# Fifty-six slots instead of sixty-four per group of rows in a two-layer graph kernel

## The chip, the cores and the metric

The kernel runs on one core of a Trainium2 chip. A core has five engines with their own instruction streams: TensorE (PE), VectorE (DVE), ScalarE (ACT), GpSimd (POOL) and SyncE (SP, which here only issues transfers), and 16 DMA engines. The metric is the device time of one execution in microseconds (us). All times ahead of the prediction are of the kernel before the change.

## The reference

There are 8192 nodes with 64 features each (`x`), and a dense 8192 x 8192 matrix `adj` of zeros and ones, in which about one entry in 4096 is one. Two layers follow each other:

```
h  = relu(layernorm(x))
# layer 0: attention along the edges
h0 = lorentz_linear(h, W, b);  q = lorentz_linear(h0, Wq, bq);  k = lorentz_linear(h0, Wk, bk)
att     = adj * sigmoid((2 + 2 * (qm @ k.T)) / att_scale + att_bias)   # qm: q, first column negated
support = att @ h0
x = x + support / sqrt(max(|inner(support)|, 1e-8))
# layer 1: graph convolution
h  = relu(layernorm(x));  A = adj + I;  d = rsqrt(rowsum(A))
out = (d A d) @ (h @ W1 + b1)
x = x + leaky_relu(batchnorm(out))
```

Only the entries of `adj` that are one matter to `att @ h0` and to `A @ ...`.

## The kernel before, in words

The kernel turns the dense matrix into lists of columns and then gathers the rows that it needs.

**Compressing the matrix.** `adj` is read in blocks of 128 rows by 1024 columns (512 KB), 512 of them, into a ring of 16 slots (`adj_ring`). Sixteen blocks, 2048 rows, make a section; eight sections side by side make a supertile, and there are four supertiles. SyncE issues the block loads and, before it reuses a slot, waits for the two engines that read a block: DVE, which compares it with one (L833), and ACT, which sums its absolute values as a check (L579). PE packs each group of 16 rows into one partition (L659): the key of a column is a bit pattern of the 16 rows, above the column's number. DVE reads a finished section with MAX8 into `candidates` (L780, L783). When a supertile is complete, DVE **compacts** it in rounds: MAX8, FIND_INDEX8 and MATCH_REPLACE8 over 512 candidates (L792 to L794) take the eight greatest keys of each group out. After eight rounds each of the 128 groups has `SLOTS` = 64 slots. The rounds are dealt out over the steps of the next supertile's first section, one per block from step `EB` = 4 on; those of the last supertile follow the stream. `TURN_SLOTS` (the step at which PE turns the slots) and the step at which DVE builds the columns and the bit mask (L808 to L819) follow from the number of rounds. PE turns two groups at a time into one column of indices (L640, L641): group 2c in partitions 0 to 63, group 2c+1 in partitions 64 to 127. A **pair** of groups is thus one column of `slot_columns` and 32 columns of `slot_mask`.

If a group has as many occupied columns as it has slots (`over`, L796), or the counted ones differ from the summed ones, a flag sends both layers to a dense path (`Dense`).

**Layer 0 beside the stream.** The hidden vectors and the keys are computed during the first supertile and written to a table in HBM of 128 floats a row. From then on the work goes in 32 **batches** of 256 rows, eight pairs each. POOL gathers eight times 128 table rows of 512 bytes by an indirect DMA (L902). PE turns the gathered keys, eight blocks of 128 x 64, with the helper `turn`: the first by a plain matmul with the identity (L286), the other seven by `transpose` (L288); `pe_first` calls it at step 13 of a section. ACT copies the turned keys out of PSUM (L336, step 14), PE multiplies them with the queries (L317, step 15), ACT applies the sigmoid (L341), DVE masks (L350), and PE sums the gathered rows (L326, L328). DVE, ACT and PE then carry the 256 rows to the table of layer 1 (class `Nodes`, L387, L390, L397, L439). All of it is written into the same instruction streams as the work on the blocks, step by step, one batch per section. Each engine works through its stream in the order written, so a wait in a batch's step holds up the blocks that follow it on that engine. The last eight batches (24 to 31) run after the stream, with four gather buffers in place of two.

**Layer 1.** POOL gathers from the second table, 256 times 128 rows of 256 bytes (L1100), two buffers of eight gathers deep. PE multiplies with the mask (L1130), DVE adds up (L1173 to L1190). Batch statistics, the last elementwise work (L1235 to L1247) and the stores end the kernel.

Of the kernel before, what the change touches and what calls it, by code (L numbers as in the profile page):

```python
# [19 lines left out]
P = 128  # L20
# [14 lines left out]
SLOTS = 64  # L35
# [4 lines left out]
PB = 8  # L40
# [29 lines left out]
def host_constants(n):  # L70
# [3 lines left out]
    f = np.zeros((P, P + P + 2 * SLOTS), np.float32)  # L74
    f[:, 0:P] = np.eye(P)
    f[:, P:2 * P] = 1.0
    for c in range(SLOTS):
        f[2 * c, 2 * P + c] = 1.0
        f[2 * c + 1, 2 * P + SLOTS + c] = 1.0
# [6 lines left out]
    for p in range(P):  # L86
        h = p // SLOTS
        i[p, h * GR:(h + 1) * GR] = 2 ** np.arange(GR)
# [5 lines left out]
def graph_layers(nc, x, adj, W0, b0, scale0, Wq, bq, scale_q, Wk, bk, scale_k, att_bias, att_scale,  # L94
# [8 lines left out]
    PAIRS = 64  # L103
# [12 lines left out]
    with ExitStack() as ctx:  # L116
# [59 lines left out]
        cf = sb("const_f_sb", [P, 2 * P + 2 * SLOTS])  # L176
# [19 lines left out]
        sel_even = cf[:, 2 * P:2 * P + SLOTS]  # L196
        sel_odd = cf[:, 2 * P + SLOTS:2 * P + 2 * SLOTS]
# [123 lines left out]
        def pe_second(pe, i, b, odd):  # L321
            if i == 2:
                pe.wait_ge(S["attm_ready"], b + 1)
                for t in range(PB):
                    q, r = 32 * (t % 4), t // 4
                    pe.matmul(work[q:q + 32, 512 + r * D:512 + (r + 1) * D], attm[:, t * 32:(t + 1) * 32],  # L326
                              rows_gathered(b, odd)[:, t, D:2 * D], start=True, stop=True, tile_position=(0, q))
                    ins = pe.matmul(work[q:q + 32, 512 + TB * D + r:512 + TB * D + r + 1],  # L328
                                    mstat[:, 0, t * 32:(t + 1) * 32], ones[:, 0:1],
# [3 lines left out]
        def act_first(act, i, b, place=work):  # L333
            if i == 14:
                act.wait_ge(S["keys_turned"], b + 1)
                act.activation(keyT[:], place[0:D, :], ACT.Copy).then_inc(S["keys_copied"], 1)  # L336

        def act_second(act, i, b, place=work):
            if i == 0:
                act.wait_ge(S["scores_ready"], b + 1)  # L340
                act.activation(att[:], place[:, 0:PB * 32], ACT.Sigmoid, bias=att_s[:, 1:2],  # L341
                               scale=att_s[:, 0:1]).then_inc(S["att_ready"], 1)

        def dve_second(dve, i, b, dst):
            if i == 0:
                then(V.tensor_copy(mstat[:, 0, :], mask[:, bass.ds(b * (PB * 32), PB * 32)]))
            if i == 1:
                dve.wait_ge(S["att_ready"], b + 1)

                V.tensor_tensor(attm[:], att[:], mstat[:, 0, :], ALU.mult).then_inc(S["attm_ready"], 1)  # L350
# [135 lines left out]
        with nc.Block() as block:  # L486
# [116 lines left out]
            def _(pe):  # L603
# [31 lines left out]
                def turn_slots(t):  # L635

                    pe.wait_ge(S["slots_ready"], t + 1)
                    for j, src in enumerate((colpad, bitpad)):
                        o = slot_ps[:, j * PAIRS:(j + 1) * PAIRS]
# [52 lines left out]
            def _(dve):  # L692
# [92 lines left out]
                def compact_step(i, t):  # L785
# [20 lines left out]
                    if i == TURN_SLOTS + 1:  # L806
                        dve.wait_ge(S["slots_turned"], t + 1)
                        V.tensor_copy(biti[:], slot_ps[:, PAIRS:2 * PAIRS])  # L808

                        V.tensor_copy(columns[:, bass.ds(t * PAIRS, PAIRS)], slot_ps[:, 0:PAIRS])\  # L810
                            .then_inc(S["columns_ready"], 1)
                        dve.wait_ge(S["columns_ready"], t + 1)
                    if i in (TURN_SLOTS + 1, TURN_SLOTS + 2):
                        h = i - TURN_SLOTS - 1
                        then(V.tensor_tensor(
                            bits.rearrange("p (c r) -> p c r", r=32),
# [474 lines left out]
```

## Time and profile before

The two runs shown took 1369.95 and 1374.4 us, a median of 1372.18. The profiled execution has a span of 1372.0 us from its first to its last instruction; the page shows nothing around it.

| | us |
|---|---|
| span of the profiled execution | 1372.0 |
| PE busy / weight loads | 692.0 / 343.5 |
| DVE busy | 791.7 |
| ACT busy | 761.2 |
| POOL busy | 535.2 |
| compacting instructions L792, L793, L794, 32 each | 22.0, 21.9, 21.6 |
| gathers of layer 0 (224 and 32) | 249.6 and 30.8 |
| gathers of layer 1 (256) | 243.1 |

Busy time counts the instructions of an engine in one execution; it doesn't say whether anybody waited for them. The granted clock is that of PE: 0.5 is 1.2 GHz and 1.0 is 2.4 GHz; its mean over the span is 0.63. A group of the trace is named by line, engine, operation and by its output and inputs. What follows an arrow in brackets is what ended the engine's idle time before the instruction. An fp32 matmul shows as two records, a transpose as one.

### The profile page before, as it was taken

To read this page: it belongs to the slowest core of one execution; us is meant where nothing else is said; L and a number is where in the kernel's file an instruction comes from. 1 tells how busy PE (TensorE), PEld (TensorE's weight loads), DVE (VectorE), ACT (ScalarE), POOL (GpSimd) and SP (SyncE) were. 2 spreads that over 40 slices of the span, in tenths; PEclk is the share of its full clock that TensorE was granted. 3 is DMA by queue.
4 is the path that set the end of the run, shared out by engine and by line. 5 is a ranking of instruction groups with operands and counts; after the bars stand their busy time and mean duration, and the time that the engine had idled before them with its cause. 6 is when DMAs were issued, how large, how long until landed. Compare 5 with 4: busy or idle time off the path is not lost. (4 is left out here: it accounts for less than half of the span.)

```text
span 1372.0 us, 18046 instructions
## 1 busy us (share of the span) xinstructions
PE 692.0 (50%) x4159; PEld 343.5 (25%) x4159; DVE 791.7 (58%) x2204; ACT 761.2 (55%) x1362; POOL 535.2 (39%) x523
## 2 busy tenths in 40 slices
PE   3667667567777476877476777367710000000000
PEld 1333333222323132323133332155500000000000
DVE  4787687967676977677886767732431111111118
ACT  4888898588989488998669898322310000000000
POOL 0000000063352054343053425067337777777773
PEclk9788877577656577666576665555555555555555
DMA  9999889799999699999689996012111111111112
GB/s 308 392 388 346 310 309 330 246 360 371 387 370 384 199 329 373 378 375 374 236 294 379 364 388 253 6 47 52 38 21 27 27 26 25 26 27 26 25 26 61
DMA packets 119069, 305.40 MB, mean 223 GB/s; under 512 B 35046, under 2 KB 45158, under 8 KB 119014
## 3 DMA queue, kind: packets, MB, share of 16 engines
q1 hardware_dynamic: 85670, 273.30, 54.5%
q0 software_dynamic: 16384, 25.20, 7.3%
q10 hardware_dynamic: 16960, 6.29, 1.7%
q8 instruction: 19, 0.31, 0.1%
q14 instruction: 36, 0.29, 0.1%
HBM read 296.34 MB, written 8.39 MB: 222 GB/s over the span
## 5 line engine op out<-in xcount | busy, mean ns | idle before, releaser
L579 ACT ACTIVATE adj_abs<-adj_ring 128x1024 bf16<-128x1024 f32 x512 | 533.0, 1044 | 7.7 <-DVE chunk_q_rows L773 4.7
L659 PE MATMUL packed_ones<-adj_is_one,const_b_sb 128*128 128x512 bf16 x1024 | 399.3, 519 | 247.9 <-DVE adj_is_one L833 247.5
L902 POOL DMA_INDIRECT gathered<-key_and_h_table,slot_columns x224 | 249.6, 1114 | 687.3 <-DMA key_and_h_table<-gathered 276.5
L833 DVE TENSOR_SCALAR adj_is_one<-adj_ring 128x1024 bf16<-128x1024 f32 x512 | 335.6, 700 | 11.3 <-PE packed_ones L659 5.7
L1100 POOL DMA_INDIRECT gathered<-y_table,slot_columns x256 | 243.1, 950 | 115.0 <-issue 115.0
L659 PEld LDWEIGHTS packed_ones<-adj_is_one,const_b_sb 128*128 128x128 bf16 x1024 | 100.2, 116 | 473.2 <-DVE adj_is_one L833 412.7
L1155 ACT ACTIVATE batch_mask<-slot_mask 128x256 f32 (+1 forms) x32 | 13.2, 416 | 302.3 <-PE work L1130 294.8
L1130 PE MATMUL work<-gathered,batch_mask 128*32 128x64 f32 x512 | 20.9, 313 | 310.4 <-DMA gathered<-y_table,slot_columns 310.4
L1173 DVE TENSOR_TENSOR batch_centred<-work,y_rows 128x128 f32<-128x128 f32 x32 | 9.3, 292 | 263.5 <-PE work L1130 263.5
L579 ACT ACTIVATION_READ_ACCUMULATOR adj_abs<-adj_ring (+1 forms) x512 | 97.0, 190 | 0.0
L1130 PEld LDWEIGHTS work<-gathered,batch_mask 128*32 128x32 f32 x512 | 13.8, 158 | 317.6 <-issue 291.8
L350 DVE TENSOR_TENSOR attention_masked<-attention,batch_mask 128x256 f32<-128x256 f32 x32 | 13.6, 425 | 99.7 <-ACT attention L341 99.6
L780 DVE MAX8 best_of_subsections<-packed_ones 128x8 f32<-128x128 f32 x256 | 53.7, 282 | 0.0
L317 PE MATMUL work<-q_transposed,chunk_transposed 64*128 (+1 forms) x384 | 48.8, 279 | 7.6 <-ACT chunk_transposed L336 7.6
L336 ACT ACTIVATE chunk_transposed<-work 64x1024 f32<-64x1024 f32 x24 | 24.4, 1018 | 49.4 <-PE work L288 49.4
L317 PEld LDWEIGHTS work<-q_transposed,chunk_transposed 64*128 64x128 f32 x384 | 46.2, 193 | 19.4 <-issue 14.8
L387 ACT ACT_TABLE_LOAD x28 | 35.9, 1283 | 3.9 <-DVE y_rows L439 3.4
L390 ACT ACTIVATE batch_stats<-batch_stats,ln_eps 128x2 f32<-128x2 f32 x24 | 7.1, 296 | 53.6 <-DVE batch_stats L431 53.6
L341 ACT ACT_TABLE_LOAD x28 | 35.9, 1283 | 0.5
L288 PE MATMUL work<-const_f_sb,gathered 128*64 128x128 f32 x224 | 35.6, 307 | 0.0
L902 POOL DMA_INDIRECT adj_ring<-key_and_h_table,slot_columns x32 | 30.8, 961 | 9.8 <-issue 9.8
L439 DVE TENSOR_TENSOR y_rows<-side_work,inv_sqrt_degree 128x128 f32 (+1 forms) x24 | 7.0, 291 | 46.9 <-PE side_work L379 46.9
(234 smaller groups left out, 1012.7 us busy)
## 6 DMA issues: line engine op xcount, KB each, us to landing
adj_ring<-in_adj SPq DMA_DIRECT2D x512, 512.0 KB, 5.9
key_and_h_table<-gathered ACTq DMA_DIRECT2D x8, 512.0 KB, 9.2
gathered<-y_table,slot_columns POOLq DMA_INDIRECT x256, 2.5
gathered<-key_and_h_table,slot_columns POOLq DMA_INDIRECT x224, 2.5
out<-x_rows SPq DMA_DIRECT2D x8, 256.0 KB, 2.6
y_table<-y_rows ACTq DMA_DIRECT2D x24, 64.0 KB
adj_ring<-key_and_h_table,slot_columns POOLq DMA_INDIRECT x32
y_table<-y_rows ACTq DMA_DIRECT2D x4, 128.0 KB
```

The costliest lines, as they stand in the source:

```text
L288: ins = pe.transpose(dst[0:D, t * P:(t + 1) * P], src(t), ident)
L317: ins = pe.matmul(place[:, t * 32:(t + 1) * 32], keyT[:, t * P:(t + 1) * P], qT[:, bass.ds(b * (PB * 32) + t * 32, 32)], start=True, stop= ...
L336: act.activation(keyT[:], place[0:D, :], ACT.Copy).then_inc(S["keys_copied"], 1)
L341: act.activation(att[:], place[:, 0:PB * 32], ACT.Sigmoid, bias=att_s[:, 1:2], scale=att_s[:, 0:1]).then_inc(S["att_ready"], 1)
L387: act.activation(st[:, 1, :], st[:, 0, :], ACT.Sqrt).then_inc(S["norm_root"], 1)
L579: act.activation(absb[:, i % 2, :], ring[:, slot, :], ACT.Abs, accum_out=rowsum[:, bass.ds(16 * n + i, 1)]).then_inc(row_summed, 1)
L659: ins = pe.matmul(key_ps[odd][:, cols], cb[:, 120 - 8 * i:248 - 8 * i], eqb[:, i % EB, cols], start=False, stop=(i == 15))
L780: ins = V.max(best[:, odd, 8 * u:8 * u + 8], key_ps[odd][:, SUB * u:SUB * (u + 1)])
L833: V.tensor_scalar(eqb[:, e, :], ring[:, slot, :], 1.0, None, ALU.is_equal)\
L902: nc.gpsimd.indirect_dma_start(into[:, q, :], None, table[:, :], bass.IndirectOffsetOnAxis(column, 0))\
L1100: nc.gpsimd.indirect_dma_start(ygat[:, b % 2, q, :], None, ytable[:, :], bass.IndirectOffsetOnAxis(column, 0))\
L1130: ins = pe.matmul(work[q:q + 32, 512 * odd + r * D:512 * odd + (r + 1) * D], mstat[:, odd, t * 32:(t + 1) * 32], ygat[:, odd, t, :], start ...
```

## The change

A group gets 56 slots in place of 64. Two groups fill 112 partitions (`USED`) of a pair's column; the number of pairs stays 64 per supertile. Compaction takes seven rounds. What follows the rounds moves one step forward. Every gather has 112 rows. The products, the mask, the sigmoid and the copy of the turned keys work on 112 partitions or, where the slots lie along the free axis, on 112 of each 128 columns. The keys are turned by eight plain matmuls in place of a call of `turn`. The core of the diff, without the constants' renamings and the mask's and layer 1's further `0:USED` slices:

```diff
-SLOTS = 64
+SLOTS = 56
+PAIRS = 64
+USED = 2 * SLOTS
...
@@ pe_first
-                turn(pe, lambda t: rows[:, t, 0:D], b, None, "keys_turned", PB, place)
+                for t in range(PB):
+                    ins = pe.matmul(place[0:D, t * P:t * P + USED], rows[0:USED, t, 0:D], ident[0:USED, 0:USED],
+                                    start=True, stop=True)
+                ins.then_inc(S["keys_turned"], 1)
...
-                    ins = pe.matmul(place[:, t * 32:(t + 1) * 32], keyT[:, t * P:(t + 1) * P],
+                    ins = pe.matmul(place[0:USED, t * 32:(t + 1) * 32], keyT[:, t * P:t * P + USED],
                                     qT[:, bass.ds(b * (PB * 32) + t * 32, 32)], start=True, stop=True)
@@ pe_second
-                    pe.matmul(work[q:q + 32, 512 + r * D:512 + (r + 1) * D], attm[:, t * 32:(t + 1) * 32],
-                              rows_gathered(b, odd)[:, t, D:2 * D], start=True, stop=True, tile_position=(0, q))
+                    pe.matmul(work[q:q + 32, 512 + r * D:512 + (r + 1) * D], attm[0:USED, t * 32:(t + 1) * 32],
+                              rows_gathered(b, odd)[0:USED, t, D:2 * D], start=True, stop=True, tile_position=(0, q))
...
@@ act_first
-                act.activation(keyT[:], place[0:D, :], ACT.Copy).then_inc(S["keys_copied"], 1)
+                each = lambda a: a.rearrange("d (t p) -> d t p", p=P)[:, :, 0:USED]
+                act.activation(each(keyT), each(place[0:D, :]), ACT.Copy).then_inc(S["keys_copied"], 1)
@@ act_second
-                act.activation(att[:], place[:, 0:PB * 32], ACT.Sigmoid, bias=att_s[:, 1:2],
-                               scale=att_s[:, 0:1]).then_inc(S["att_ready"], 1)
+                act.activation(att[0:USED, :], place[0:USED, 0:PB * 32], ACT.Sigmoid, bias=att_s[0:USED, 1:2],
+                               scale=att_s[0:USED, 0:1]).then_inc(S["att_ready"], 1)
...
@@ gathers of layer 0
-                        column = columns[:, b * PB + q:b * PB + q + 1]
-                        nc.gpsimd.indirect_dma_start(into[:, q, :], None, table[:, :],
+                        column = columns[0:USED, b * PB + q:b * PB + q + 1]
+                        nc.gpsimd.indirect_dma_start(into[0:USED, q, :], None, table[:, :],
                                                      bass.IndirectOffsetOnAxis(column, 0))\
                             .then_inc(arrived, 16)
@@ gathers of layer 1
-                            column = columns[:, b * PB + q:b * PB + q + 1]
-                            nc.gpsimd.indirect_dma_start(ygat[:, b % 2, q, :], None, ytable[:, :],
+                            column = columns[0:USED, b * PB + q:b * PB + q + 1]
+                            nc.gpsimd.indirect_dma_start(ygat[0:USED, b % 2, q, :], None, ytable[:, :],
                                                          bass.IndirectOffsetOnAxis(column, 0))\
                                 .then_inc(ygathered[b % 2], 16)
```

`TURN_SLOTS = EB + SLOTS // 8 + 1` becomes 12 instead of 13 by itself, and the loop over rounds in `compact_step` runs from step 4 to step 10 instead of 11.

## Rows read from the trace of the kernel before

**Rows 1.** Busy us (records) in four stretches; last: TensorE clock, DMA share, GB/s
```profile
0.00:862.00 862.00, 586.80 (x3000) 262.87 (x3001) 641.20 (x1740) 709.59 (x1277) 217.83 (x196) 0.70 0.93 336
862.00:896.00 34.00, 8.94 (x75) 6.75 (x73) 26.69 (x85) 6.07 (x9) 0.02 (x1) 0.57 0.01 3
896.00:978.00 82.00, 58.74 (x455) 47.83 (x454) 27.57 (x94) 23.92 (x31) 62.73 (x64) 0.52 0.22 54
...
1011.70:1336.00 324.30, 21.08 (x498) 13.82 (x498) 53.15 (x191) 12.48 (x30) 243.09 (x256) 0.50 0.14 26
```

**Rows 2.** Waits of SyncE's queue: total us, times, longest; whole span
```profile
SPq L516 <- ACT adj_abs L579: 349.4, 436, 6.0
```

**Rows 3.** Groups by line: busy us, mean ns, idle before them; whole span
```profile
L579 ACT ACTIVATE adj_abs<-adj_ring 128x1024 bf16<-128x1024 f32 x512 | 533.0, 1044 | 7.7 <-DVE chunk_q_rows L773 4.7 <-ACT adj_abs L579 2.1 <-DVE bad L713 0.6
...
L1100 POOL DMA_INDIRECT gathered<-y_table,slot_columns x256 | 243.1, 950 | 115.0 <-issue 115.0
```

**Rows 4.** Order of time on ACT, one steady section: start, us, work, idle
```profile
379.05 0.21 ACT L387 ACTIVATE batch_stats<-batch_stats 128x4 f32<-128x4 f32 x1
...
391.45 1.02 ACT L336 ACTIVATE chunk_transposed<-work 64x1024 f32<-64x1024 f32 x1 [0.69 <-PE work L288]
...
402.93 0.21 ACT L387 ACTIVATE batch_stats<-batch_stats 128x4 f32<-128x4 f32 x1
```

**Rows 5.** Order of time on PE, the same section
```profile
383.51 2.74 PE L659 MATMUL packed_ones<-adj_is_one,const_b_sb 128*128 128x512 bf16 x6 [2.28 <-DVE adj_is_one L833]
...
390.09 0.43 PE L286 MATMUL work<-const_f_sb,gathered 128*64 128x128 f32 x2
390.46 0.95 PE L288 MATMUL work<-const_f_sb,gathered 128*64 128x128 f32 x7
391.25 1.03 PE L659 MATMUL packed_ones<-adj_is_one,const_b_sb 128*128 128x512 bf16 x4
```

**Rows 6.** The copy L336: min/median/max ns, first and last start; 220 to 400
```profile
L336 ACT ACTIVATE chunk_transposed<-work x5: 1017/1017/1019, 295.4 to 391.4; 64x1024 f32<-64x1024 f32 x5
```

**Rows 7.** Order of time on POOL, first and last gather of layer 1
```profile
1011.71 0.94 POOL L1100 DMA_INDIRECT gathered<-y_table,slot_columns  x1 [33.79 <-issue]
...
1335.06 0.94 POOL L1100 DMA_INDIRECT gathered<-y_table,slot_columns  x1 [0.31 <-issue]
```

**Rows 8.** Order of time on PE, a run of plain fp32 matmuls
```profile
52.59 2.74 PE L629 MATMUL work<-wqk_aug,chunk_h_transposed 65*128 65x128 f32 x16
55.17 0.60 PE L659 MATMUL packed_ones<-adj_is_one,const_b_sb 128*128 128x512 bf16 x2
```

**Rows 9.** Groups by line, two copies of different width on ACT
```profile
L336 ACT ACTIVATE chunk_transposed<-work 64x1024 f32<-64x1024 f32 x24 | 24.4, 1018 | 49.4 <-PE work L288 49.4
...
L397 ACT ACTIVATE batch_transposed<-side_work 64x256 f32<-64x256 f32 x24 | 9.1, 378 | 16.4 <-PE side_work L374 16.4
```

**Rows 10.** Order of time on DVE, start and end of a compaction round
```profile
453.00 0.69 DVE L792 MAX8 slot_keys<-candidates 128x8 f32<-128x512 f32 x1
...
455.31 0.69 DVE L833 TENSOR_SCALAR adj_is_one<-adj_ring 128x1024 bf16<-128x1024 f32 x1
```

**Rows 11.** Order of time on PE, last eight batches of layer 0
```profile
928.89 0.69 PE L286 MATMUL packed_ones<-const_f_sb,adj_ring 128*64 128x128 f32 x2 [2.27 <-DMA adj_ring<-key_and_h_table,slot_columns]
929.51 1.70 PE L288 MATMUL packed_ones<-const_f_sb,adj_ring 128*64 128x128 f32 x7
931.14 0.46 PE L326 MATMUL work<-gathered,attention_masked 128*32 128x64 f32 x8
...
939.20 0.69 PE L286 MATMUL packed_ones<-const_f_sb,adj_ring 128*64 128x128 f32 x2 [3.26 <-DMA adj_ring<-key_and_h_table,slot_columns]
...
980.01 0.69 PE L286 MATMUL packed_ones<-const_f_sb,adj_ring 128*64 128x128 f32 x2 [2.56 <-DMA adj_ring<-key_and_h_table,slot_columns]
```

**Rows 12.** Gathers by line on POOL: min/median/max ns, first and last start
```profile
L1100 POOL DMA_INDIRECT gathered<-y_table,slot_columns x256: 939/944/1067, 1011.7 to 1335.1; - x128
L902 POOL DMA_INDIRECT gathered<-key_and_h_table,slot_columns x224: 940/1006/1837, 277.0 to 956.7; - x112
```

More of the change, by code:

```diff
@@ L72, in host_constants @@
     import numpy as np
-    f = np.zeros((P, P + P + 2 * SLOTS), np.float32)
+    f = np.zeros((P, P + P + 2 * PAIRS), np.float32)
     f[:, 0:P] = np.eye(P)
     f[:, P:2 * P] = 1.0
-    for c in range(SLOTS):
+    for c in range(PAIRS):
         f[2 * c, 2 * P + c] = 1.0
-        f[2 * c + 1, 2 * P + SLOTS + c] = 1.0
+        f[2 * c + 1, 2 * P + PAIRS + c] = 1.0
     b = np.zeros((P, 248 + P + SEC), np.float32)
@@ L85, in host_constants @@
     i = np.zeros((P, 2 * GR), np.int32)
-    for p in range(P):
+    for p in range(USED):
         h = p // SLOTS
@@ L102, in graph_layers @@
     NB = ST * BPS
-    PAIRS = 64
     NC = NT // CT
@@ L175, in graph_layers @@
         wnat = sb("w_natural", [D, 3, D])
-        cf = sb("const_f_sb", [P, 2 * P + 2 * SLOTS])
+        cf = sb("const_f_sb", [P, 2 * P + 2 * PAIRS])
         cb = sb("const_b_sb", [P, 248 + P + SEC], BF16)
@@ L195, in graph_layers @@
         ones = cf[:, P:2 * P]
-        sel_even = cf[:, 2 * P:2 * P + SLOTS]
-        sel_odd = cf[:, 2 * P + SLOTS:2 * P + 2 * SLOTS]
+        sel_even = cf[:, 2 * P:2 * P + PAIRS]
+        sel_odd = cf[:, 2 * P + PAIRS:2 * P + 2 * PAIRS]
         ones_row = cb[:, 248:248 + P]
@@ L807, in compact_step @@
                         dve.wait_ge(S["slots_turned"], t + 1)
-                        V.tensor_copy(biti[:], slot_ps[:, PAIRS:2 * PAIRS])
-                        V.tensor_copy(columns[:, bass.ds(t * PAIRS, PAIRS)], slot_ps[:, 0:PAIRS])\
+                        V.tensor_copy(biti[0:USED, :], slot_ps[0:USED, PAIRS:2 * PAIRS])
+                        V.tensor_copy(columns[0:USED, bass.ds(t * PAIRS, PAIRS)], slot_ps[0:USED, 0:PAIRS])\
                             .then_inc(S["columns_ready"], 1)
@@ L815, in compact_step @@
                         then(V.tensor_tensor(
-                            bits.rearrange("p (c r) -> p c r", r=32),
-                            biti[:, h * half:(h + 1) * half].unsqueeze(2).to_broadcast([P, half, 32]),
-                            ci[:].unsqueeze(1).to_broadcast([P, half, 32]), ALU.bitwise_and))
-                        ins = V.tensor_scalar(mask[:, bass.ds(t * (PAIRS * 32) + h * half * 32, half * 32)], bits,
+                            bits.rearrange("p (c r) -> p c r", r=32)[0:USED],
+                            biti[0:USED, h * half:(h + 1) * half].unsqueeze(2).to_broadcast([USED, half, 32]),
+                            ci[0:USED, :].unsqueeze(1).to_broadcast([USED, half, 32]), ALU.bitwise_and))
+                        ins = V.tensor_scalar(mask[0:USED, bass.ds(t * (PAIRS * 32) + h * half * 32, half * 32)], bits[0:USED, :],
                                               1.0, None, ALU.min)
@@ L1154, in mask_of @@
                             act.wait_ge(B["product_ready"], b - 1)
-                        act.activation(mstat[:, odd, :], mask[:, bass.ds(b * (PB * 32), PB * 32)], ACT.Copy)\
+                        act.activation(mstat[0:USED, odd, :], mask[0:USED, bass.ds(b * (PB * 32), PB * 32)], ACT.Copy)\
                             .then_inc(B["mask_ready"], 1)
```

10 lines of the change are left out of this document (5 added, 5 removed).

## The prediction

> **What bounds the kernel now.** I first read the table of stages [rows 1]. It shows three regimes. Up to 862 us the matrix streams in, with the DMA engines 93% busy. Until 896 almost only DVE works. From 896 to 978, and again from 1011.7 to 1336, POOL is busy three quarters of the time and DMA is nearly idle.
>
> In the stream, full DMA engines suggest a DMA bound; the waits say otherwise. SyncE, which issues the blocks, waits most for ACT to release a ring slot [rows 2], while ACT's pass over a block sat idle 7.7 us over 512 blocks, none of it for an arriving block [rows 3]. The consumers are the bound. The order of time shows which loop: in one steady section ACT's L387 ends at 379.26, PE then waits for DVE until 383.51 and works on up to the turn of the gathered keys (390.09 to 391.25), and ACT, which has already waited 0.69 us for that turn, copies at 391.45 and reaches the next L387 at 402.93 [rows 4, 5]. That is 23.88 us from L387 to L387. The copies of batches 0 to 4 lie 96.0 us apart over four sections, 24.0 each [rows 6], so this loop sets the pace. **The turn of the keys is on it.**
>
> In layer 1 POOL issues 256 gathers; the last starts 323.35 us after the first, over 255 steps 1.268 us apiece, 0.944 of it the instruction and 0.30 a pause before the next. its idle time before them is put down to issue alone, to no other engine [rows 3, 7].
>
> **The change, part by part.**
>
> *Turning the keys.* Now a batch's turn is one matmul in two records (L286 x2) and seven transposes in one record each (L288 x7) [rows 5]. The change writes all eight as plain matmuls: sixteen records instead of nine, each with its own weight load. Now: 0.37 us for the pair, 0.79 for the seven (391.25 - 390.46), 1.16 together; a transpose costs 0.113. The trace has no run of plain fp32 matmuls with 64-column weights, so I bound a record. Below: a transpose's pace times 112/128, 0.099. Above: line L629, also fp32, 128 moving columns but wider weights, sixteen records in 55.17 - 52.59 = 2.58 us, 0.161 [rows 8]. With the first pair kept at 0.37 and fourteen more, the turn takes 1.75 to 2.63, so +0.59 to +1.47. The two rows are equally near (one has the weights, the other the two-record form), so I take the middle, +1.03. The copy behind it shrinks from 1024 to 896 columns: (1018 - 378)/768 = 0.833 ns a column, -0.107 us [rows 9]. Net +0.92 per batch (0.48 to 1.36). Since ACT already waits for the turn, nothing covers it; what is late next is ACT's pass over the following blocks and so the release of ring slots. 23 batches (0 to 22) are turned inside the stream: **+21.2 us** (11.0 to 31.3).
>
> *Seven rounds of compaction.* A round is 455.31 - 453.00 = 2.31 us of DVE [rows 10]. It runs four times; in three of them the stream stands behind DVE, in the last one (862 to 896) everything does [rows 1]. Slot turning and mask building move one step earlier on PE and DVE; their instructions and their order among each other stay, so this moves nothing but the round. Three rounds in the stream: **-6.9 us**; the fourth, -2.3, is counted in the next part. The narrower slot instructions (56 columns for 64), the sigmoid and the mask on 112 partitions I put at nothing: they keep, or nearly keep, the length along which an engine works.
>
> *The last eight batches of layer 0.* PE runs here at half the clock (0.52 granted [rows 1]). The turn from 928.89 takes 2.25 us up to 931.14: 0.62 for the pair, 0.233 per transpose [rows 11]. Records between 0.204 (0.233 x 112/128) and 0.31 (half the pair) give +1.22 to +2.71; the middle, less the copy, is +1.9 (1.1 to 2.6). PE waits for a gather 2.27 and 3.26 us early on and 2.56 before the last turn at 980.01 [rows 11]. Four turns (batches 23 to 26) before the second of these waits add 7.6 against 5.5 of room: 2.1 late. Four more up to the last turn add 7.6 against 2.56: 5.0. The last turn itself: 1.9. Together 9.0, less the fourth round 2.3: **+6.7 us** (+0.6 to +13.0, and about one less at the low end if gathers come sooner). That the 64 gathers here may be cheaper gains nothing in the middle case, because PE has become the later one.
>
> *The gathers of layer 1.* 112 rows in place of 128. All gathers of the trace have 128 rows, so a row's price does not show. Below nothing saved: 0. Above: the whole 0.944 in proportion, 0.118 per gather. I count as fixed as much as the pause between gathers, 0.30 (an estimate: it is what POOL spends per gather anyway), and take (0.944 - 0.30)/8 = 0.08: 256 x 0.08 = **-20.5 us** (0 to -30.2). The work behind the gathers stays covered: of the 324.3 us PE is busy 21.1, ACT 12.5 and DVE 53.2 [rows 1], so at any price in these bounds POOL is the last.
>
> The Trainium skill speaks against this part: its page "DMA: Bandwidth & Descriptors", section "Anatomy of one DMA — SWDGE (gpsimd) path", calls descriptor generation a small, variable part and says that many descriptors can be emitted before the added cost shows. By that the gather part would be 0 and the sum the first rival's. No row here varies the number of rows, so the trace neither confirms nor denies it.
>
> **The sum** is 21.2 - 6.9 + 6.7 - 20.5 = +0.5 us on the profiled span of 1372.0, which lies 0.2 under the median of the runs shown: **1373 us**. By the bounds alone: 1345 (11.0 - 6.9 - 0.5 - 30.2) to 1409 (31.3 - 6.9 + 13.0).
>
> **Rivals.**
>
> *1. A gather costs the same for any number of rows.* For: the 256-byte rows of layer 1 take the same 0.94 us as the fastest gathers of the twice as long rows [rows 12], so bytes at least don't count. Against: 0.944 us is long for a mere set-up. Then 21.2 - 6.9 + 6.7 = +21.0: 1393 us, slower. It is slower by over 2% (27.4 us, about what a measurement of this kernel can tell from no change) once the turns cost a quarter more than I took. Chance 0.30.
>
> *2. The longer turn is hidden.* PE could be granted the higher clock earlier because it works more, or the added weight loads could overlap. For: the same transposes take 0.113 us each in the stream and 0.233 in the last batches [rows 5, 11], so PE's speed isn't fixed. Against: ACT waits 0.69 us for the turn already [rows 4]. Then -6.9 - 2.3 - 20.5 and about -4 from cheaper gathers in the last eight batches (64 x 0.08 = 5.1, held by the PE waits): 1338 us; with the gather of rival 1 as well, 1363. Chance 0.14.
>
> *3. A gather of 112 rows is dearer.* 112 rows are seven for each of the 16 DMA engines, no longer a power of two; if that costs POOL as much as I bounded as a gain, +0.118 each, the sum is 21.0 + 30.2: 1423 us. With the turns as I take them, it decides from +0.025 us per gather on. Nothing in the profile speaks for it. Chance 0.06.
>
> *The change does something else.* More than 55 occupied columns in a group of 16 rows would send the kernel to its dense path. The reference's matrix, drawn with its seed 0, has at most 49 in any of its 512 groups, so I give this no chance of its own.
>
> **How the numbers follow.** The forecast has 0.50: nearly all within 2%, 0.02 over on either side. Rival 1 adds 0.21 within and 0.09 slower. Rival 2 adds 0.09 faster and 0.05 within. Rival 3 adds 0.06 slower. Sums: faster 0.11, within 2% 0.72, slower 0.17. The range 1350 to 1398 takes in the forecast's bounds but for their corners, rival 1 with the middle turn, and rival 2 with unchanged gathers; left out are rival 3, the rest of rival 2 and the upper end of rival 1, about 2 in 10.
>
> **What would show it.** The turn: sixteen records of L286's kind in place of nine, 2.2 us from the first to the next PE work in the stream, and the copies of neighbouring batches 24.9 us apart instead of 24.0. The rounds: 28 of each search instruction instead of 32, and the stretch without DMA 2.3 us shorter. The last batches: PE's waits for gathers gone or small, and the end of layer 0 later than the stream's end explains. The gathers: 1.19 us from start to start; 1.27 would be rival 1. I am wrong if neighbouring copies stay 24.0 apart (rival 2) or if gathers save more than 0.118 each.

## The result and the profile after

The changed kernel takes **1353.5 us** (1353.0 and 1353.9) against 1372.2: a ratio of 0.9865, with a 95% interval from 0.9826 to 0.9903. It is 18.7 us faster, where the forecast was no change; beside other runs of before on another chip it was 14.9 us faster (ratio 0.9893, 0.9869 to 0.9917). The profiled execution has a span of 1351.0 us, 21.0 less than that of before.

Stages of the changed kernel, columns as in [rows 1]:

```profile
0.00:848.00 848.00, 546.49 (x3079) 262.80 (x3140) 628.30 (x1722) 704.36 (x1272) 214.24 (x196) 0.76 0.94 340
848.00:882.00 34.00, 10.18 (x93) 7.81 (x91) 25.25 (x81) 8.50 (x15) 0.00 (x0) 0.60 0.01 2
882.00:964.00 82.00, 58.11 (x515) 51.80 (x514) 27.45 (x94) 23.06 (x31) 62.08 (x64) 0.58 0.20 48
...
997.40:1315.00 317.60, 21.08 (x498) 13.82 (x498) 53.02 (x191) 12.49 (x30) 239.89 (x256) 0.50 0.12 23
```

PE's granted clock is higher wherever keys are turned: 0.76 for 0.70 in the stream, 0.58 for 0.52 in the last eight batches. Order of time on PE, one settled section (answers to [rows 5]):

```profile
382.04 2.18 PE L664 MATMUL packed_ones<-adj_is_one,const_b_sb 128*128 128x512 bf16 x6
384.06 0.56 PE L384 MATMUL side_work<-w_aug,batch_transposed 65*128 65x64 f32 x4
384.45 0.60 PE L664 MATMUL packed_ones<-adj_is_one,const_b_sb 128*128 128x512 bf16 x2
384.98 1.75 PE L315 MATMUL work<-const_f_sb,gathered 112*64 112x112 f32 x16
386.66 0.61 PE L664 MATMUL packed_ones<-adj_is_one,const_b_sb 128*128 128x512 bf16 x2
```

The turn is sixteen records, 1.68 us up to the next PE work (386.66 - 384.98) in place of 1.16. The six matmuls ahead of it pack blocks of the matrix. In the kernel before, the six that stand at this place are not those at 383.51 in [rows 5] but these:

```profile
387.02 2.31 PE L659 MATMUL packed_ones<-adj_is_one,const_b_sb 128*128 128x512 bf16 x6
```

They took 2.31 us and take 2.18 now. On ACT, the copies behind the turns (answers to [rows 4, 6]; the last two stand before and after the section that follows a compaction):

```profile
338.80 0.91 ACT L341 ACTIVATE chunk_transposed<-work 64x896 f32<-64x896 f32 x1 [1.16 <-PE work L315]
362.81 0.91 ACT L341 ACTIVATE chunk_transposed<-work 64x896 f32<-64x896 f32 x1 [1.04 <-PE work L315]
386.76 0.91 ACT L341 ACTIVATE chunk_transposed<-work 64x896 f32<-64x896 f32 x1 [0.98 <-PE work L315]
...
477.96 0.91 ACT L341 ACTIVATE chunk_transposed<-work 64x896 f32<-64x896 f32 x1 [9.33 <-PE work L315]
500.44 0.91 ACT L341 ACTIVATE chunk_transposed<-work 64x896 f32<-64x896 f32 x1
```

ACT waits 0.98 to 1.16 us for the turn instead of 0.69, and yet the copies are 24.0 us apart, as before, not 24.9. The last two are only 22.5 apart, and ACT does not wait at the second. In the kernel before, the same two stand like this:

```profile
483.23 1.02 ACT L336 ACTIVATE chunk_transposed<-work 64x1024 f32<-64x1024 f32 x1 [9.82 <-PE work L288]
507.21 1.02 ACT L336 ACTIVATE chunk_transposed<-work 64x1024 f32<-64x1024 f32 x1 [0.97 <-PE work L288]
```

Gathers of the changed kernel by line, and their idle time (answers to [rows 12, 3]):

```profile
L1105 POOL DMA_INDIRECT gathered<-y_table,slot_columns x256: 929/933/1055, 997.4 to 1314.1; - x128
L907 POOL DMA_INDIRECT gathered<-key_and_h_table,slot_columns x224: 927/954/2382, 271.2 to 942.2; - x112
...
L1105 POOL DMA_INDIRECT gathered<-y_table,slot_columns x256 | 239.9, 937 | 111.8 <-issue 111.8
```

A gather is 0.011 us shorter, not 0.08. Two of the last eight batches' turns (answers to [rows 11]):

```profile
914.94 3.25 PE L315 MATMUL packed_ones<-const_f_sb,adj_ring 112*64 112x112 f32 x16 [3.06 <-DMA adj_ring<-key_and_h_table,slot_columns]
...
944.72 3.25 PE L315 MATMUL packed_ones<-const_f_sb,gathered 112*64 112x112 f32 x16 [0.46 <-DMA gathered<-key_and_h_table,slot_columns]
```

**Where the 21.0 us of the two profiles went**, from the starts of copies, gathers and ACT's last block (863.41 and 852.07):

| stretch | before | after | difference |
|---|---|---|---|
| start to the copy of batch 0 | 295.39 | 290.31 | -5.1 |
| batch 0 to 6, settled sections | 143.83 | 144.28 | +0.5 |
| 6 to 8, compaction and the section behind it | 67.99 | 65.85 | -2.1 |
| 8 to 14 | 143.65 | 142.57 | -1.1 |
| 14 to 16, compaction again | 67.97 | 65.76 | -2.2 |
| 16 to ACT's last block | 144.58 | 143.30 | -1.3 |
| to the first gather of batch 24 | 32.6 | 30.0 | -2.6 |
| to the first gather of layer 1 | 115.7 | 115.3 | -0.4 |
| layer 1, first to last gather | 323.35 | 316.66 | -6.7 |

The first line is largely scatter. In the profile of before one of the first eight sections takes 30.2 us instead of 27.2, in that of the changed kernel one takes 25.8; in a second profile of the changed kernel one takes 30.2, and its copy of batch 0 comes at 293.03. So 18.7 us is on the high side. An estimate: 15 to 16 us belong to the change (14.9 on the other chip; 21.0 - 5.1 = 15.9 between the profiles without that line).

### The profile page after: what moved, and what is told of

It is laid out like the page before. It is cut to its first block and busy times, and to the rows that moved or that the text cites. A ratio compares the mean times of both kernels' runs of the same rounds, so it can differ in the third digit from the quotient of the medians.

```text
span 1351.0 us, 18418 instructions
## 1 busy us (share of the span) xinstructions
PE 652.8 (48%) x4323; PEld 349.6 (26%) x4383; DVE 777.2 (58%) x2184; ACT 757.5 (56%) x1362; POOL 527.7 (39%) x523
## 5 line engine op out<-in xcount | busy, mean ns | idle before, releaser
L664 PE MATMUL packed_ones<-adj_is_one,const_b_sb 128*128 128x512 bf16 x986 | 361.2, 484 | 275.0 <-DVE adj_is_one L838 269.3
L1160 ACT ACTIVATE batch_mask<-slot_mask 112x256 f32 (+1 forms) x32 | 13.2, 416 | 295.6 <-PE work L1135 288.3
L1135 PE MATMUL work<-gathered,batch_mask 112*32 112x64 f32 x512 | 20.9, 313 | 303.6 <-DMA gathered<-y_table,slot_columns 303.6
L1135 PEld LDWEIGHTS work<-gathered,batch_mask 112*32 112x32 f32 x512 | 13.8, 158 | 310.8 <-issue 285.3
L355 DVE TENSOR_TENSOR attention_masked<-attention,batch_mask 112x256 f32<-112x256 f32 x32 | 13.6, 426 | 108.2 <-ACT attention L346 108.1
L315 PE MATMUL work<-const_f_sb,gathered 112*64 112x112 f32 x384 | 47.9, 285 | 5.2 <-DMA gathered<-key_and_h_table,slot_columns 5.2
L341 ACT ACTIVATE chunk_transposed<-work 64x896 f32<-64x896 f32 x24 | 21.9, 911 | 44.8 <-PE work L315 44.7
L315 PEld LDWEIGHTS work<-const_f_sb,gathered 112*64 112x64 f32 x384 | 42.3, 152 | 16.0 <-issue 10.2
L321 PE MATMUL work<-q_transposed,chunk_transposed 64*112 (+1 forms) x384 | 42.0, 260 | 3.2 <-ACT chunk_transposed L341 1.0
L321 PEld LDWEIGHTS work<-q_transposed,chunk_transposed 64*112 64x112 f32 x384 | 39.5, 175 | 14.7 <-issue 11.8
L907 POOL DMA_INDIRECT adj_ring<-key_and_h_table,slot_columns x32 | 30.3, 947 | 9.7 <-issue 9.7
```

Source lines behind the costliest of these rows:

```text
L315: ins = pe.matmul(place[0:D, t * P:t * P + USED], rows[0:USED, t, 0:D], ident[0:USED, 0:USED], start=True, stop=True)
L321: ins = pe.matmul(place[0:USED, t * 32:(t + 1) * 32], keyT[:, t * P:t * P + USED], qT[:, bass.ds(b * (PB * 32) + t * 32, 32)], start=True, ...
L341: act.activation(each(keyT), each(place[0:D, :]), ACT.Copy).then_inc(S["keys_copied"], 1)
L664: ins = pe.matmul(key_ps[odd][:, cols], cb[:, 120 - 8 * i:248 - 8 * i], eqb[:, i % EB, cols], start=False, stop=(i == 15))
L907: nc.gpsimd.indirect_dma_start(into[0:USED, q, :], None, table[:, :], bass.IndirectOffsetOnAxis(column, 0))\
L1135: ins = pe.matmul(work[q:q + 32, 512 * odd + r * D:512 * odd + (r + 1) * D], mstat[0:USED, odd, t * 32:(t + 1) * 32], ygat[0:USED, odd, t, :],
```

## The experiments

The diffs are shortened; dots stand for lines that are left out. A **settled** section is one in which the distance from copy to copy hardly changes any more.

**Seven rounds alone.** The kernel before with the number of rounds cut, 64 slots kept (the eighth group of eight slots stays empty):

```diff
+ROUNDS = 7
...
-                    if EB <= i < EB + SLOTS // 8:
+                    if EB <= i < EB + ROUNDS:
```

> The kernel before with seven rounds of compaction and nothing else of the change: 64 slots, the last eight of them empty, gathers of 128 rows, the keys turned by transposes. Theory A (the rounds carry most of the gain, the longer turn hardly lengthens the section loop): four rounds of 2.31 us, so 9 to 10 us less than before, half of the whole gain. Theory B (the turn costs about 0.4 us per batch, some 10 us, and rounds, gathers and lighter gather traffic give about 28 together): also about 9 less. Rival C (the rounds were hidden and the gain lies in the gathers): no change.

1368.9 us against 1371.0, ratio 1.0004 (0.9983 to 1.0025): nothing that can be told from zero, the "no change" of rival C. Its copies around a compaction:

```profile
435.11 1.02 ACT L337 ACTIVATE chunk_transposed<-work 64x1024 f32<-64x1024 f32 x1 [0.68 <-PE work L289]
477.90 1.02 ACT L337 ACTIVATE chunk_transposed<-work 64x1024 f32<-64x1024 f32 x1 [8.62 <-PE work L289]
503.51 1.02 ACT L337 ACTIVATE chunk_transposed<-work 64x1024 f32<-64x1024 f32 x1 [0.54 <-PE work L289]
```

The compaction's section is 42.8 us instead of 44.0; the next is 25.6 instead of 24.0. What the round saves is given back a section later. There ACT waits 2.18 us for the products with the queries. They run while PE's granted clock is still 0.50 (up to 487.0) and take 3.62 us; in the kernel before, where the clock is 1.00 from 484.3 on, they take 1.97 and ACT does not wait. First this kernel on PE and ACT, then the kernel before on PE:

```profile
480.82 3.62 PE L318 MATMUL work<-q_transposed,chunk_transposed 64*128 64x32 f32 x16
484.48 0.57 ACT L342 ACTIVATE attention<-work,att_scale_bias 128x256 f32<-128x256 f32 x1 [2.18 <-PE work L318]
...
484.73 1.97 PE L317 MATMUL work<-q_transposed,chunk_transposed 64*128 64x32 f32 x16
```

Only the round after the stream shows (30.3 us from ACT's last block to the next gather instead of 32.6).

**Plain turns alone.** The kernel before with eight plain matmuls on 128 partitions.

```diff
-                turn(pe, lambda t: rows[:, t, 0:D], b, None, "keys_turned", PB, place)
+                for t in range(PB):
+                    ins = pe.matmul(place[0:D, t * P:(t + 1) * P], rows[:, t, 0:D], ident,
+                                    start=True, stop=True)
...
```

> The kernel before with all eight key blocks turned by plain matmuls of 128 columns, nothing else changed. Theory A: the copies of neighbouring batches stay within 0.2 us of the 24.0 of before, and the time within 4 us of before. Theory B, and the step as the prediction put it: the loop takes the turn's whole extra length, 0.5 us or more per batch and more in the last eight batches, so 12 to 30 us slower than before.

1372.7 us, ratio 1.0020 (0.9996 to 1.0045), with a mean granted clock of 0.684 in place of 0.63. The dearer turn costs nothing that can be told from zero, and settled copies are 23.9 to 24.0 us apart: theory A. From the start of the turn to the copy it takes 2.00 us in place of 1.36, but the six packing matmuls ahead of it take 1.55 in place of 2.31:

```profile
360.48 1.55 PE L662 MATMUL packed_ones<-adj_is_one,const_b_sb 128*128 128x512 bf16 x6
```

**The changed kernel with transposes.** The turn's last seven blocks as transposes of 112 rows again.

```diff
-                    ins = pe.matmul(place[0:D, t * P:t * P + USED], rows[0:USED, t, 0:D], ident[0:USED, 0:USED],
-                                    start=True, stop=True)
...
+                    ins = pe.transpose(place[0:D, t * P:t * P + USED], rows[0:USED, t, 0:D], ident[0:USED, 0:USED])
```

> The changed kernel with seven of the eight turns back as transposes, of 112 rows. Theory A: within 3 us of the changed kernel. Theory B: 8 to 12 us faster than the changed kernel.

1351.1 us, ratio 0.9869 (0.9825 to 0.9912), 2 to 3 us below the changed kernel on other chips (1353.5 and 1354.3): theory A again, from the other side.

**The changed kernel with gathers of 128 rows.** The sixteen further rows get valid indices and nobody uses them.

```diff
-                            column = columns[0:USED, b * PB + q:b * PB + q + 1]
+                            column = columns[:, b * PB + q:b * PB + q + 1]
...
```

> The changed kernel with every gather at 128 rows again; the 16 extra rows are fetched and not used. Theory A: the gathers of layer 1 start 0.013 us later each, 3 to 4 us slower than the changed kernel, and the stream's sections keep their length. Theory B: the stream slows too, by the traffic of 192 gathers that are an eighth bigger, 6 to 10 us slower in all.

1364.9 us (1363.3 to 1369.4), ratio 0.9971 (0.9950 to 0.9992): about 11 us of the gain is gone, more than either theory said. Layer 1 accounts for 6 of them: 1.2655 us a step, and two long pauses between gathers, which all four kernels with 128 rows so far have after the 113th and the 225th gather and those with 112 rows do not have. In the stream it has lost part of the gain behind a compaction: that section is 24.0 us the first time, as in the kernel before, and 22.4 the second time, as in the changed one. The first of them in the kernel before, in order of time on POOL (the usual pause is 0.30):

```profile
1152.21 0.94 POOL L1100 DMA_INDIRECT gathered<-y_table,slot_columns  x1 [0.30 <-issue]
1155.19 0.94 POOL L1100 DMA_INDIRECT gathered<-y_table,slot_columns  x1 [2.03 <-issue]
```

**A ladder of rows.** The kernel before, layer 1 with ever fewer rows.

```diff
-                            column = columns[:, b * PB + q:b * PB + q + 1]
...
+                            n = 128 - 16 * (b // 4)
+                            column = columns[0:n, b * PB + q:b * PB + q + 1]
...
```

> The kernel before, but the gathers of layer 1 take fewer rows from one group of four batches to the next: 128, 112, 96, and so on down to 16, thirty-two gathers of each size (rows left out, so layer 1's products lack them). Theory A, a gather costs POOL about the same for any rows: 0.944 us at 128 rows, 0.013 less for every 16 rows fewer, so about 0.85 at 16 rows, and starts 1.25 to 1.16 us apart; layer 1 some 10 us shorter. Theory B, my forecast's 0.08 us for 16 rows: 0.944 down to about 0.38, layer 1 some 70 us shorter. For the two long pauses of the kernel before (after the 113th and the 227th gather): if they come by rows fetched, the first should move back from about the 113th gather to about the 139th and the second should not come at all; if they come by number of gathers, they stay after the 113th and the 227th.

Gathers of layer 1 by size (min/median/max ns): 128, 112, 96 and at the end 16 rows:

```profile
L1101 POOL DMA_INDIRECT gathered<-y_table,slot_columns x32: 938/944/1015, 1006.7 to 1045.5; - x32
L1101 POOL DMA_INDIRECT gathered<-y_table,slot_columns x32: 922/925/1052, 1046.7 to 1085.1; - x32
L1101 POOL DMA_INDIRECT gathered<-y_table,slot_columns x33: 905/910/992, 1085.1 to 1124.0; - x33
...
L1101 POOL DMA_INDIRECT gathered<-y_table,slot_columns x32: 832/837/932, 1278.0 to 1313.5; - x32
```

(944 - 837)/7 = 15 ns for sixteen rows. That is theory A; in this one execution (1352.5 us) layer 1 is 16.5 us shorter, 1.20 us a step. Neither guess on the pauses holds: there is none at all.

**The turn twice.** The changed kernel with its eight matmuls done two times.

```diff
-                for t in range(PB):
+                for t in [*range(PB), *range(PB)]:
```

> The changed kernel with the eight matmuls of each turn written twice, the same result both times; PE works 1.75 us longer a batch in the stream. Theory A, the turn is not on the loop that sets the pace (ACT's passes set it, and ACT's wait for the turn is time it has over): within 10 us of the changed kernel, copies of neighbouring batches 24.0 to 24.3 us apart. Theory B, the turn is on the loop, and its dearer form was only paid back by a PE that got there sooner: 1.75 us on each of 23 batches, 40 us in the stream and 10 to 20 in the last eight batches, about 1405 us, copies 25.7 us apart.

1395.2 us, ratio to before 1.0197 (1.0163 to 1.0230), 41 us above the changed kernel of the same chip. The turn **is** on the loop; theory B holds, and copies come about 25.0 and 26.1 us apart by turns. PE in a section of it:

```profile
387.43 1.53 PE L664 MATMUL packed_ones<-adj_is_one,const_b_sb 128*128 128x512 bf16 x6
...
389.71 3.28 PE L315 MATMUL work<-const_f_sb,gathered 112*64 112x112 f32 x32
```

The same six packing matmuls ahead of the turn take 1.53 us here, 2.18 in the changed kernel: something ahead of the turn gets shorter when the turn gets longer.

**The rows alone.** The changed kernel with transposes and with an eighth round whose result is unused.

```diff
+ROUNDS = 8
...
-                    if EB <= i < EB + SLOTS // 8:
+                    if EB <= i < EB + ROUNDS:
...
```

> The changed kernel with the turn as transposes again and with an eighth round of compaction whose result nobody uses, so that of the change only the 112 rows are left. Theory A, rows and rounds count together in the stream, rounds for the smaller part: 1355 to 1360 us. Theory B, the rows alone carry it: 1351 to 1353 us, as with seven rounds. Rival C, the rows give only what they give in layer 1, about 7 us, and it takes the rounds for the rest: 1362 to 1365 us.

1352.1 us, ratio 0.9880 (0.9851 to 0.9909); seven rounds gave 1351.1. Theory B: the 112 rows alone carry the gain. Copies around a compaction, with eight rounds:

```profile
431.39 0.91 ACT L345 ACTIVATE chunk_transposed<-work 64x896 f32<-64x896 f32 x1 [0.90 <-PE work L320]
474.85 0.91 ACT L345 ACTIVATE chunk_transposed<-work 64x896 f32<-64x896 f32 x1 [9.39 <-PE work L320]
497.22 0.91 ACT L345 ACTIVATE chunk_transposed<-work 64x896 f32<-64x896 f32 x1
```

43.5 + 22.4 us; with seven rounds and transposes it is 42.2 + 24.4. The round is given back here too. In a settled section of this kernel the six packing matmuls take 2.60 us, and the turn takes 1.03 (383.45 - 382.42):

```profile
379.06 2.60 PE L668 MATMUL packed_ones<-adj_is_one,const_b_sb 128*128 128x512 bf16 x6
...
382.42 0.41 PE L317 MATMUL work<-const_f_sb,gathered 112*64 112x112 f32 x2
382.76 0.86 PE L320 MATMUL work<-const_f_sb,gathered 112*64 112x112 f32 x7
383.45 0.81 PE L668 MATMUL packed_ones<-adj_is_one,const_b_sb 128*128 128x512 bf16 x3
```

The changed kernel has a turn of 1.68 us and a packing of 2.18: of the 0.65 us by which its turn is dearer, 0.42 are paid back just ahead of it.

**The changed kernel again**, unchanged:

> The changed kernel as it is, beside the others on the same chip: 1351 to 1356 us by every theory; it is the measure for the doubled turn and for the eight rounds.

1354.3 us (1352.8 to 1355.9).

**Half of the turn twice.**

```diff
-                for t in range(PB):
+                for t in [*range(PB // 2), *range(PB)]:
```

> The changed kernel with four of the eight matmuls of each turn written twice, the same result; PE works 0.8 us longer a batch in the stream and 1.6 longer in the last eight batches. Theory A, the section gives a longer turn back: the turn ends later against the moment at which PE's granted clock rises, so more of the six bit-packing matmuls ahead of it run at 2.4 GHz instead of 1.2; they shrink from 2.2 to about 1.5 us, copies stay 23.9 to 24.2 us apart, and the whole is 2 to 9 us above the changed kernel (1355 to 1363), most of it in the last eight batches. Theory B, the loop takes every microsecond of the turn as the doubled turn did: 0.8 us on each of 23 batches more, copies 24.7 apart, 1375 to 1382 us.

1368.4 us, ratio to before 0.9989 (0.9973 to 1.0006): 14 us above the changed kernel, between the two theories. Their details part them:

```profile
386.06 1.46 PE L664 MATMUL packed_ones<-adj_is_one,const_b_sb 128*128 128x512 bf16 x6
...
388.28 2.51 PE L315 MATMUL work<-const_f_sb,gathered 112*64 112x112 f32 x24
```

The packing shrinks to 1.46 us, and the copies of settled sections are 24.0 us apart (366.83, 390.83), so theory A holds for them. The last eight batches take 5 us more, as it said (120.3 us to layer 1 instead of 115.3). What it missed are the sections behind a compaction, 23.8 and 24.2 us again, much as in the kernel before.

**Zeros in PE's gaps.** If the clock ahead of the turn sets the section, a busier PE should shorten it. Matmuls with zero weights add zero to the packing:

```diff
                         ins.then_inc(packed, 1)
+                        for _ in range({1: 3, 3: 3, 4: 3, 6: 4}.get(i, 0) if later else 0):
+                            pe.matmul(key_ps[odd][0:112, 0:512], cb[:, 0:112], cb[:, 248 + P:248 + P + 512],
+                                      start=False, stop=False)
```

> The changed kernel with thirteen matmuls of zero weights in every later section, put where PE waits for DVE (they add zero to the packing, 0.2 us each at 2.4 GHz and 0.43 at 1.2), so that PE is busier in the half-clock stretch ahead of the turn. Theory A, PE's clock ahead of the turn sets the section: the six packing matmuls take 1.3 to 1.5 us in place of 2.2, ACT no longer waits for the turn, copies come 22.4 to 23.0 us apart as they do right after a compaction, 1320 to 1340 us. Theory B, ACT's own passes set the section: copies 23.9 apart as before, 1350 to 1357 us. Rival C, the added matmuls hold up the packing and DVE behind it: slower, 1360 to 1380 us.

1354.3 us, ratio 0.9887 (0.9858 to 0.9915): no gain, as theory B said. But PE's matmuls ahead of the turn still took 2.08 us, because the one low stretch that was left lay on them. A second kernel had zeros in the first sections too:

> As the run before, and eleven such matmuls in each of the first eight or nine sections too, where ACT waits 0.7 to 2.2 us for the turn of the queries. Theory A: those sections shrink from 27.2 to 25 to 26.5 us as well, 5 to 15 us below the run before. Theory B: 1350 to 1357 us. Rival C: slower than the run before.

1353.3 us; those sections stay at 27.2.

**The gaps filled.** With 7, 7, 7 and 12 zeros in the four gaps of the changed kernel,

```diff
+                        for _ in range({1: 7, 3: 7, 4: 7, 6: 12}.get(i, 0) if later else 0):
```

> The changed kernel with 33 matmuls of zero weights in each later section instead of 13 (7, 7, 7 and 12 in the four gaps in which PE waits for DVE), so that nearly no gap is left. With 13 the granted clock was high for 20.5 of 23.9 us, and the one low stretch lay just on the matmuls ahead of the turn. Theory A, that last low stretch holds the section at 23.9: without it the six packing matmuls take 1.3 us, ACT does not wait for the turn, sections settle at 22.2 to 22.8, 1325 to 1340 us. Theory B, another thing holds the settled section: 23.7 to 23.9 still, 1350 to 1357 us. Rival C, the gaps are needed and the zeros delay the packing: slower than 1360 us.

**1338.8 us** (1337.3 to 1342.4), ratio to before 0.9786 (0.9763 to 0.9810): theory A, 15 us below the changed kernel of other chips and the fastest of all. The same filling of the kernel before:

> The kernel before with the same 33 matmuls. Theory A, in the stream the change gained only by when PE's clock rises: then before gets the same stream as the run above, and stays behind it by what layer 1 and the tail give, 7 to 10 us. Theory B, the 112 rows give the stream something of their own (shorter instructions, fewer bytes): it stays 15 to 20 us behind.

1357.7 us, ratio 0.9909 (0.9887 to 0.9931): 12 us below before and 19 behind the run above, as theory B said. One settled section, from copy to copy (columns as in [rows 1]), first of the kernel before, then the changed one, half of the turn twice, thirteen zeros, the gaps filled, and before with the gaps filled:

```profile
367.57:391.45 23.88, 18.12 (x99) 7.65 (x98) 17.06 (x50) 21.60 (x40) 9.27 (x8) 0.64 1.00 370
```
```profile
362.81:386.76 23.95, 16.92 (x104) 7.68 (x106) 16.80 (x51) 21.49 (x39) 9.14 (x8) 0.71 1.01 366
```
```profile
366.83:390.83 24.00, 16.92 (x114) 8.23 (x114) 16.80 (x50) 21.45 (x40) 9.14 (x8) 0.79 1.01 362
```
```profile
362.42:386.16 23.74, 17.97 (x119) 8.86 (x119) 16.79 (x51) 21.43 (x39) 9.14 (x8) 0.93 1.03 388
```
```profile
359.97:382.78 22.81, 20.96 (x137) 10.98 (x139) 16.80 (x50) 21.32 (x41) 9.15 (x8) 1.00 1.03 393
```
```profile
362.45:385.70 23.25, 20.42 (x130) 10.62 (x131) 17.16 (x50) 21.43 (x40) 8.89 (x8) 1.00 1.03 397
```

The clock goes from 0.64 to 0.93 while the section stays within 0.3 us of 23.9; at 1.00 it gives way, to 22.8. With the gaps filled in both, the changed kernel is still 0.44 us a section ahead: 0.10 is the shorter copy, 0.33 a shorter wait of ACT for DVE (1.43 for 1.76), with DVE 0.36 less busy. In neither does ACT wait for the turn. So the rows have an effect of their own in the stream, beside the clock's.

**Why 23.9.** The traces show what so different kernels have in common. Stretches of one granted clock, of the changed kernel and then of the one with thirteen zeros:

```profile
345.96:359.59 13.63, 8.56 (x20) 2.19 (x20) 11.54 (x37) 12.18 (x24) 9.14 (x8) 0.50 1.02 368
359.61:369.83 10.22, 8.16 (x85) 5.37 (x84) 5.11 (x12) 9.15 (x17) 0.00 (x0) 1.00 1.03 395
369.85:383.49 13.64, 8.67 (x25) 2.29 (x22) 11.66 (x38) 12.19 (x23) 9.14 (x8) 0.50 0.99 344
383.51:393.73 10.22, 8.16 (x85) 5.34 (x83) 5.07 (x12) 9.21 (x18) 0.00 (x0) 1.00 1.03 394
```
```profile
358.90:379.36 20.46, 15.07 (x112) 7.88 (x110) 13.96 (x45) 18.30 (x33) 7.72 (x7) 1.00 1.03 396
382.80:403.26 20.46, 14.91 (x111) 7.83 (x109) 14.12 (x45) 18.14 (x33) 7.87 (x7) 1.00 1.03 391
```

In both, the clock rises once in a section, and one rise is 23.9 us behind the other (359.60 and 383.50; 358.89 and 382.79). It is so in the kernel before as well (340.96, 364.85, 388.75). The rises have this distance while the copies do not have it yet: from 335.71 to 359.60 in the changed kernel, whose copies of that turn are 24.01 apart, and from 335.00 to 358.89 with thirteen zeros, where they are 23.60 apart. Then the copies come to it: in the changed kernel from above (24.12, 24.01, 23.95, 23.92, 23.90), with thirteen zeros from below (23.31, 23.60, 23.74, 23.82, 23.85). In the first, the turn moves back against the rise and the six packing matmuls, from their start to the next PE work, shrink from 2.08 to 1.98 us; in the second it moves forward and they grow from 1.77 to 2.03. So a settled section is as long as the rises are apart. Twice in each run with thirteen zeros a section of 25.3 to 25.5 us and one of 23.0 break the series. With the gaps filled there is no rise in the section shown, and it takes 22.8 us. Why the rises keep their distance no run shows.

## Why the forecast was wrong

**The bound was read rightly, its consequence was not.** The turn is on the loop: doubling it cost 41 us. The step that failed is "since ACT already waits for the turn, nothing covers it". Something ahead of the turn covered it, on PE itself. In each settled section PE's granted clock rises from 1.2 to 2.4 GHz shortly before the turn (383.50 and 384.98 in the changed kernel). When the turn is longer, the section's work shifts against that rise, and more of the six packing matmuls fall behind it: with 112 rows they take 2.60 us with the 1.03 us turn, 2.18 with 1.68, 1.46 with 2.44 (390.72 - 388.28), and the copies are 23.83, 23.95 and 24.00 apart. Once the six run at full clock little is left to give, and a turn of 3.2 us costs nearly in full. The section stays as long as the clock's rises are apart, 23.89 us; why they are is open.

From the kernel before to the changed one the packing gave back only a part, 0.13 us. From the start of the turn to the copy it takes 1.78 us for 1.36, +0.42; the copy is 0.11 shorter and ACT's wait for DVE in the same loop another 0.11 (1.42 for 1.53). That leaves less than 0.1 us a section. Plain turns alone show the full effect: +0.64 and -0.76.

The mechanism is close to that of the forecast's second rival, which had 0.14, and whose case with unchanged gathers gave 1363. The forecast's own sign of being wrong, copies that stay 24.0 apart, came true. But the rises did not come at shorter distances because PE had more to do; the work moved against them.

**Term by term**, forecast and profile: the turn in the stream +21.2 and +0.5; the rounds there -6.9 and nothing that shows; the last eight batches with the fourth round +6.7 and -3.0; the gathers of layer 1 -20.5 and -6.7; and -6.7 behind the compactions and -5.1 ahead of batch 0 that were in no term. The turn and the gathers, 21 and 14 us off, missed in opposite directions. That 1353.5 still lies within the stated 1350 to 1398 is luck.

**The turn's size** was half of what I took. The turn grew by 0.52 us, below my lower bound of 0.59. Its sixteen records run at 0.105 us, just above the transposes' pace of the lower bound (0.099), and not half way to [rows 8]; and the first pair, which I kept at 0.37, takes 0.21 like the others. The copy shrank by 0.107 as computed. Net +0.41 a batch, and of that the loop took 0.1.

**The rounds** gave the stream nothing, for -6.9. "The stream stands behind DVE" is true inside the compaction's section; but 42.8 + 25.6 against 44.0 + 24.0 shows that the section behind it takes the gain back, with products that run at the low clock and ACT's wait of 2.18 us for them. The fourth round gave 2.6 us for 2.3.

**The last eight batches** were to be 9.0 us later without that round, and came 0.4 earlier. Up to the next PE work a turn takes 3.18 us (914.94 to 918.12) for 2.25 where the clock is low, +0.9 instead of about +2.0. PE's waits for gathers hardly fell: 3.06, 2.50, 0.46 and 1.44 against 2.27, 3.26 and 2.56 us, so the turns did not eat them up. PE's busy time stayed instead (58.11 for 58.74 us), at a granted clock of 0.58 for 0.52 and with 112 rows; which of the two gave how much was not separated. With plain turns of 128 rows alone this stretch took 116.3 us for 115.7. That turns do count there when they are longer still is shown by half of the turn twice, 5 us later.

**The gathers of layer 1** gave 6.7 us for 20.5: 255 steps x 0.013 = 3.3, and two pauses of 1.7 above the usual that did not come, 3.4. The ladder's 15 ns for sixteen rows stands against my 80, which took the fixed part of a gather from the pause's length; no run shows that as the fixed part, and at 16 rows 0.837 us are left. The Trainium skill's page "DMA: Bandwidth & Descriptors", section "Anatomy of one DMA — SWDGE (gpsimd) path", spoke for a small price by row, and the ladder agrees: 0.107 us between 128 and 16 rows. The first rival's premise was nearly right; its time, 1393, was not, since it carried the wrong price of the turn.

**What I left out** is the stream behind a compaction: -2.1, -1.1, -2.2 and -1.3 us in the table. In the changed kernel ACT does not wait for the first turn behind a compaction, and the sections start at 22.4 us and come back to 23.9 over some six; in the kernel before they start at 24.0. Most of this is the clock again. In the changed kernel it rises 4.3 us ahead of the second copy (496.13 and 500.44), in the kernel before 2.4 us (504.80 and 507.21), and the six packing matmuls take:

```profile
496.44 1.46 PE L664 MATMUL packed_ones<-adj_is_one,const_b_sb 128*128 128x512 bf16 x6
...
502.50 2.60 PE L659 MATMUL packed_ones<-adj_is_one,const_b_sb 128*128 128x512 bf16 x6
```

The changed kernel with gathers of 128 rows had one of each (24.0 and 22.4) in one execution, and with half of the turn twice it had 23.8, so a narrow margin seems to decide it. Which of the rows' small effects (gathers done sooner, less DVE time, shorter copies) tips it was not separated, so this part of the gain, some 7 us, is known by its place and not by its first cause.

## What to carry to other kernels

A step that others wait for can still get longer at hardly any cost when PE's clock rises just ahead of it: here 0.65 us and even 1.4 us more cost a settled section 0.1 to 0.2 us, and 2.2 us more cost it about 1.7. Look at the granted clock of the stretch before the step, and not only at who waits for it. Before a saving in one section is counted, look for a wait in the next one that can give it back. Where PE's clock falls in each turn of a loop, zero matmuls in its gaps may be worth more than the change at hand: here thirteen a section gave nothing and thirty-three, which left no low stretch in the settled section, gave 15 us.

## What the hardware showed unexpectedly

- An indirect gather costs POOL 0.944 us for 128 rows and 0.837 for 16; the pause of 0.30 us behind it stays.
- Kernels that gather 128 rows throughout pause twice for 2.0 to 2.2 us in layer 1, after the 113th and the 225th of 256 gathers; those with 112 rows, and the ladder, never. The cause is open.
- PE's granted clock rose once in each settled section, 23.89 us after the last rise, in kernels whose turns took 1.03 to 2.44 us; the sections came to that length from either side.
- Matmuls of zero weights raise PE's granted clock: from 0.71 to 1.00, the mean of a section. The Trainium skill, "TensorE: Matmul & The Clock Gate", section "Part 1: The HAM clock gate (the "warmup" mystery)", says that the clock follows how busy PE has been; here thirteen zeros a section left one low stretch, and thirty-three left none.
- An fp32 plain matmul of 64 weight columns and 112 moving ones costs 0.105 us a record (1.68/16) at 2.4 GHz, a transpose of 128 columns 0.113.
